# VectorE makes a head's link factors before its C multiplication

## The chip, the cores and the metric

The kernel runs on one core of one Trainium2 chip. The metric is the device time of one launch in microseconds, as the median of several runs. The profile is one further execution, traced by the hardware; its times are in us from the start of its span unless they are marked ns.

## The reference

The input x holds 8 batches of 512 channels by 32 by 32 tokens. Two blocks follow each other, each with a residual.

```python
x = x + _L0_conv_ref(_gn(x), ...)           # selective scan block
x = x + _L1_conv_ref(_gn(x), weight, bias)  # 1x1 convolution
```

The first block projects 512 channels to 3 x 512 (scan input, residual, gate), runs a depthwise convolution of width 3 along the 1024 tokens, makes dt, B and C of 2 heads by a small projection, permutes the tokens of each head, and scans them with a state of 8 per channel:

```python
def step(h, inp):
    dA_t, dB_t, x_t, C_t = inp
    h = dA_t[:, :, None, :] * h + dB_t[:, :, None, :] * x_t[..., None]
    y_t = jnp.einsum('bhds,bhs->bhd', h, C_t)
    return (h, y_t)
```

The result is put back in token order, multiplied with the gate, added to the residual and projected once more.

## The kernel before

The five engines run one program each and meet at semaphores. Every engine goes through the same stages by `step(i, a0, a, b, c)`: in stage i batch a = i is projected and convolved, batch b = i - 1 is scanned, batch c = i - 2 is gated, projected and finished, and the norm of batch a0 = i + 1 is made. Stages 0 to 2 and the last three are written out, stages 3 to 6 are a loop, so batches b = 2 to 5 are scanned in the loop. Each stage is `front`, `mix`, `tail`, `fin`. In stage 1 there is a scan (b = 0) but no batch c; in stage 8 the scan of the last batch (b = 7) stands beside c = 6.

`mix` is where the change lies. It runs two halves n = 0, 1; half n scans head n of batch b and gates token half n of batch c, in eight slots. A slot first takes a step of the scan and then one piece of batch c (`mixing`):

- slots 0 to 3 of `mixing`: TensorE makes gate, turned y and residual for one of four channel blocks (L594 to L596 and L739), ScalarE applies silu, VectorE makes `u` with a multiplication (L1407) and an addition (L1410).
- slots 4 to 7 of `mixing`: TensorE's out projection (L750), which needs all four blocks of `u`; ScalarE's silu; VectorE's addition to x and the statistics (L1418, L1420).

The scan steps stand by `STEP_AT` in slots 1 to 4, and the output step in slot 6 of the first half, or, for the second head, among the transposes of `tail`. In the last batch the first head's steps come two slots later (slots 3 to 6, output in slot 7), and both heads' outputs lie in `mix`. I count the 16 heads as 0 to 15 in order of time: head 2b + h.

- step 0: ScalarE makes the decays (L922) and, for both heads at once, the link exponentials (L928). VectorE makes `w_end` (L1347) and `v_in` (L1351), GpSimd spreads them to `w_own` and `v_own` (L1567).
- step 1: VectorE waits for `w_end`, multiplies the decays by the C factors (`times_c`, two halves, L1332) and by dt times B (L1362).
- step 2: VectorE sums over the states (L1367), makes `m_blk` (tile `wide`, L1371) and then the three link factors `link_t` (L1378). TensorE makes the chunk sums (L684) and turns `v_own` (L692); ScalarE copies both out of PSUM (`s_sb` L934, `vt` L942).
- step 3: TensorE waits for the three link factors and multiplies them with the chunk sums (L702 to L704); ScalarE copies the result (`h_sb`, L949).
- output step: TensorE waits for `m_blk`, `vt` and `h_sb` and makes the head's output in four groups (`scan_out`, L721, L722), VectorE adds the skip (`add_skip`, L1390).

Each engine works strictly in the order of its program. On VectorE the piece of batch c of the same slot comes right behind the scan step; on TensorE too. `repeat_c` on the SP queue loads the C factors of a batch's second head once the `times_c` of its first head is done, and GpSimd's scatter of the next batch's rows waits for both.

Of the kernel before, what the change touches and what calls it, by code (L numbers as in the profile page):

```python
# [26 lines left out]
ALU = mybir.AluOpType  # L27
# [3 lines left out]
P = 128  # L31
# [6 lines left out]
S = 8  # L38
Q = 32
CT = P // Q  # L40
NCH = N // Q
CJ = P // S
NJ = NCH // CJ
GJ = G // NJ
# [64 lines left out]
B_SUM, B_VT, B_H, B_Y, B_USES = 0, 1, 2, 3, 7  # L109
P_F, P_D, P_L, P_USES = 0, 1, 2, 3  # L110
# [4 lines left out]
def build(nc, t):  # L115
    with ExitStack() as ctx:
        def sb(name, shape, dt=F32):
            return ctx.enter_context(nc.sbuf_tensor(name, shape, dt))
# [4 lines left out]
        def sem(name):  # L123
            return ctx.enter_context(nc.semaphore(name))

        def after(eng, semaphore, value):

            if not (isinstance(value, int) and value <= 0):
                eng.wait_ge(semaphore, value)
# [22 lines left out]
        def k(name):  # L152
            lo, hi = CONST[name]
            return cst[:, lo:hi]
# [6 lines left out]
        chain = k("chain").rearrange("p (a g s c) -> p a g s c", a=2, g=GJ, s=S)  # L161
# [23 lines left out]
        link = sb("link", [P, NH, NJ, NCH])  # L185
        link_t = sb("link_t", [P, 3, GJ, S, CT])
# [89 lines left out]
        b_ready = sem("b_ready")  # L276
        b_out = [sem(f"b_out{n}") for n in range(B_BANKS)]
        p_ready = sem("p_ready")
        p_out = sem("p_out")
# [31 lines left out]
        s_link = sem("s_link")  # L311
# [91 lines left out]
        def p_scan(b):  # L403

            return 1 + P_NORM + P_NORM * (b + 1) + P_USES * b
# [653 lines left out]
        def _(dve):  # L1059
            V = nc.vector  # L1060
# [80 lines left out]
            def weight_abs(w):  # L1141

                dve.wait_ge(s_w[w], 16)
                V.tensor_reduce(w_max[:, w:w + 1], w_stage[w], AX.XY, ALU.max, apply_absolute_value=True).then_inc(s_wmax, 1)

            def weight_diag(w):

                dve.wait_ge(s_cst, 16)
                dve.wait_ge(s_wmax, w + 1)
                V.tensor_scalar(w_diag[:, w, :], ident, w_max[:, w:w + 1], None, ALU.mult).then_inc(s_wdg, 1)  # L1150

            def weight_scale(w):

                dve.wait_ge(s_wall, 3 if w else 1)
                V.tensor_reduce(w_in[:, w:w + 1], b_ps[1][:, (w + 1) * P:(w + 2) * P], AX.X, ALU.max).then_inc(s_war, 1)
                dve.wait_ge(s_war, w + 1)
                V.tensor_scalar(w_back[:, w:w + 1], w_in[:, w:w + 1], 1e-30, 1.0 / WMAX, ALU.max, ALU.mult).then_inc(s_wsc, 1)
                dve.wait_ge(s_wsc, w * 3 + 1)
                V.reciprocal(w_in[:, w:w + 1], w_back[:, w:w + 1]).then_inc(s_wsc, 2)

            def split_weights(w):

                dve.wait_ge(s_whi, w + 1)
                V.scalar_tensor_tensor(w_split[w][1], w_stage[w], w_in[:, w:w + 1], w_split[w][0], ALU.mult, ALU.subtract).then_inc(s_wlo, 1)
# [161 lines left out]
            def times_c(b, h):  # L1326

                dve.wait_ge(s_crep[h], (b + 1) * CT * 16)
                part = decay[:, :, :].rearrange("p s (g q) -> p s g q", g=G)
                c_all = c_rep[:, :].rearrange("p (q g s) -> p s g q", q=Q, g=G)  # L1330
                for g in range(0, G, G // 2):
                    ins = V.tensor_tensor(part[:, :, g:g + G // 2, :], part[:, :, g:g + G // 2, :], c_all[:, :, g:g + G // 2, :], ALU.mult)  # L1332
                ins.then_inc(s_ctime, 1)

            def scan_step(b, h, step):
                hb = b * NH + h
                if step == 0:
                    if isinstance(b, int) and hb == 0:
                        for w in (1, 2):
                            weight_abs(w)  # L1340
                            weight_diag(w)
                    if isinstance(b, int) and hb == 1:
                        split_weights(1)
                    dve.wait_ge(s_dec, (hb + 1) * S)
                    dve.wait_ge(s_dt, (b + 1) * DT_STEPS)
                    after(dve, s_wown, hb)
                    V.tensor_tensor(w_end[:, :, :], decay[:, :, :].rearrange("p s (g q) -> p s g q", g=G)[:, :, :, Q - 1],  # L1347
                                    dtb[:, h, :, :], ALU.mult).then_inc(s_wend, 1)

                    dve.wait_ge(s_vexp, b + 1)  # L1350
                    V.tensor_tensor(v_in[:, h, :, :], v_in[:, h, :, :], xp[:, h, :, DH + 1 + S:ROW].rearrange("p g s -> p s g"),  # L1351
                                    ALU.mult).then_inc(s_vin, 1)
                    if isinstance(b, int) and hb == 0:
                        weight_scale(1)
                        weight_scale(2)

                elif step == 1:
                    dve.wait_ge(s_wend, hb + 1)
                    times_c(b, h)
                    dve.wait_ge(s_ctime, hb + 1)  # L1360
                    part = decay[:, :, :].rearrange("p s (g q) -> p (s g) q", g=G)
                    V.tensor_tensor(part, part, dtb[:, h, :, :].rearrange("p s g -> p (s g)").unsqueeze(2).broadcast_to((P, S * G, Q)),  # L1362
                                    ALU.mult).then_inc(s_mul, 1)
                elif step == 2:
                    dve.wait_ge(s_mul, hb * MUL + 1)
                    m_sum = d_rhs[:, h, :, :]
                    V.tensor_reduce(m_sum.rearrange("p g q -> p (g q)"), decay[:, :, :].rearrange("p s n -> p n s"),  # L1367
                                    AX.X, ALU.add).then_inc(s_mul, 1)
                    dve.wait_ge(s_mul, (hb + 1) * MUL)

                    V.tensor_tensor(m_blk[:, :, :, :], m_sum.unsqueeze(2).broadcast_to((P, G, CT, Q)),  # L1371
                                    upto_t.rearrange("p (c q) -> p c q", c=CT).unsqueeze(1).broadcast_to((P, G, CT, Q)),
                                    ALU.mult).then_inc(s_mblk, 1)

                    dve.wait_ge(p_out, p_scan(b) + P_USES)
                    after(dve, b_ready, (hb - 1) * B_USES + B_H + 1)
                    for a, (j0, j1, mask) in enumerate(((0, 0, 0), (0, 1, 1), (1, 1, 0))):
                        V.tensor_tensor(link_t[:, a, :, :, :],  # L1378
                                        link[:, h, j0, j1 * CJ:(j1 + 1) * CJ].rearrange("p (g c) -> p g c", g=GJ).unsqueeze(2).broadcast_to((P, GJ, S, CT)),
                                        chain[:, mask, :, :, :], ALU.mult).then_inc(s_link, 1)  # L1380
                elif step == LAST_STEP:
                    for q in range(G // 2):
                        add_skip(b, h, q)

            def add_skip(b, h, q):

                hb = b * NH + h
                use = B_Y + q
                dve.wait_ge(b_ready, hb * B_USES + use + 1)
                V.scalar_tensor_tensor(xp[:, h, 2 * q:2 * q + 2, 0:DH], xp[:, h, 2 * q:2 * q + 2, 0:DH], skip[:, h:h + 1],  # L1390
                                       b_ps[use % B_BANKS][:, :].rearrange("p (g d) -> p g d", g=2),
                                       ALU.mult, ALU.add).then_inc(b_out[use % B_BANKS], 1)
# [87 lines left out]
            def prologue():  # L1480
# [18 lines left out]
                for kt in range(KT):  # L1499
                    split_xa(0, kt)  # L1500

            run(dve, prologue, front, mixer(scan_step, mixing, late, norm_stats), tail, fin)


# [167 lines left out]
```

## Time and profile before

| | |
|---|---|
| median of 3 runs | 1505.11 us (1502.96 to 1506.11) |
| the profiled execution's own time | 1498.8 us |
| its span | 1497.0 us |
| mean granted clock of TensorE | 0.927 of full |
| busy, TensorE / VectorE / ScalarE / GpSimd | 83% / 55% / 48% / 28% |

The span runs from the first to the last instruction of the trace; 1.8 us of the execution lie around it. Busy shares are means over stages with different limits, so they say who is worth watching, not what a given wait costs.

### The profile page before, as it was taken

The numbers are of one execution on the slowest core, as the hardware profiler recorded it, in microseconds if no ns is written. First come the engines' busy times: TensorE is split into PE (matmuls) and PEld (weight loads), VectorE is DVE, ScalarE is ACT, GpSimd is POOL, SyncE is SP. The second block draws the span as 40 slices with busy tenths as digits, with TensorE's granted clock in tenths as the row PEclk, the third lists the DMA queues.
The fourth block names the chain that finished last, engine by engine and source line by source line (L and its number), as shares of the span: only waits on it lengthen the run. The fifth ranks groups of instructions, "written<-read, shape, count | busy, mean of one in ns | idle before, by whom it ended". The sixth has DMA issues, their size and how long they took to land. (4 is left out here: it accounts for less than half of the span.)

```text
span 1497.0 us, 15958 instructions
## 1 busy us (share of the span) xinstructions
PE 1243.2 (83%) x5395; PEld 628.8 (42%) x5395; DVE 822.0 (55%) x1238; ACT 715.3 (48%) x978; POOL 421.7 (28%) x450
## 2 busy tenths in 40 slices
PE   1754475899999898899989998989889988896997
PEld 0322242455445354445445453545345443452443
DVE  5885755556573756556563646555563543454233
ACT  3343344544673376355653377246553464325224
POOL 0050155202712072204720082205520162005200
PEclk9966688999999999999999999999999998997998
DMA  6114227200841046201831065202731073101002
GB/s 246 58 61 146 56 91 227 57 28 19 274 111 56 1 158 216 74 11 64 281 71 41 0 206 167 84 0 83 263 77 38 8 247 94 55 28 56 29 0 85
DMA packets 83168, 144.80 MB, mean 97 GB/s; under 512 B 25504, under 2 KB 58288, under 8 KB 80944
## 3 DMA queue, kind: packets, MB, share of 16 engines
q1 hardware_dynamic: 69392, 109.45, 23.3%
q0 software_dynamic: 12288, 34.68, 7.0%
q8 instruction: 27, 0.44, 0.1%
q10 hardware_dynamic: 1440, 0.05, 0.1%
q14 instruction: 21, 0.17, 0.0%
HBM read 92.18 MB, written 51.98 MB: 96 GB/s over the span
## 5 line engine op out<-in xcount | busy, mean ns | idle before, releaser
L750 PE MATMUL c_ps<-u_xs,out_w 128*128 128x512 f32 x512 | 229.9, 604 | 7.5 <-DVE u_xs L1410 7.5
L594 PE MATMUL c_ps<-xn,in_w 128*128 128x512 f16 x448 | 173.2, 387 | 25.0 <-ACT gt L966 23.2
L595 PE MATMUL c_ps<-xn,in_w 128*128 128x512 f16 x448 | 173.3, 387 | 0.0
L596 PE MATMUL c_ps<-xn,in_w 128*128 128x512 f16 x448 | 173.1, 386 | 0.0
L985 ACT ACTIVATE rt<-c_ps,out_b 128x512 f32<-128x512 f32 x64 | 44.0, 687 | 243.2 <-PE c_ps L750 243.2
L1599 POOL DMA_INDIRECT rows<-rows_sb,idx_a x128 | 145.0, 1133 | 33.6 <-issue 28.9
L594 PE MATMUL a_ps<-decay,in_w 128*128 128x512 f16 x256 | 104.7, 409 | 59.7 <-ACT u_xs L900 43.7
L750 PEld LDWEIGHTS c_ps<-u_xs,out_w 128*128 128x128 f32 x512 | 98.8, 195 | 125.0 <-issue 113.6
L1539 POOL DMA_INDIRECT yg<-y_rows,idx_c x128 | 138.9, 1085 | 37.8 <-issue 37.2
L1567 POOL TENSOR_TENSOR w_own<-w_end,cst 128x256 f32<-128x256 f32 x16 | 13.4, 840 | 425.1 <-DVE w_end L1347 425.1
L1518 POOL TENSOR_TENSOR rs<-gv,cst 128x4 f32<-128x4 f32 (+1 forms) x11 | 15.0, 1364 | 389.7 <-DVE gv L1206 389.7
L1418 DVE TENSOR_TENSOR x<-x,rt 128x512 f32<-128x512 f32 x56 | 38.8, 693 | 145.4 <-ACT rt L985 145.4
L595 PE MATMUL a_ps<-wide,in_w 128*128 128x512 f16 x256 | 104.2, 407 | 0.0
L596 PE MATMUL a_ps<-decay,in_w 128*128 128x512 f16 x256 | 103.9, 406 | 0.0
L1407 DVE TENSOR_TENSOR u_xs<-c_ps,gt 128x512 f32<-128x512 f32 x64 | 44.0, 688 | 93.4 <-ACT gt L969 86.2
L594 PE MATMUL c_ps<-xn,last_w 128*128 128x512 f16 x224 | 85.9, 384 | 4.7 <-DVE xn L1452 4.7
L966 ACT ACTIVATE gt<-c_ps,in_b,w_back 128x512 f32<-128x512 f32 x64 | 49.7, 776 | 79.6 <-PE c_ps L596 79.4
L974 ACT ACTIVATE rt<-c_ps,in_b,w_back 128x512 f32<-128x512 f32 x64 | 49.6, 774 | 77.7 <-PE c_ps L596 77.6
L595 PE MATMUL c_ps<-xn,last_w 128*128 128x512 f16 x224 | 86.1, 384 | 0.0
L596 PE MATMUL c_ps<-xn,last_w 128*128 128x512 f16 x224 | 86.0, 384 | 0.0
L721 PE MATMUL b_ps<-xp,wide 128*128 128x256 f32 x256 | 81.7, 403 | 0.9 <-ACT h_sb L949 0.9
L722 PE MATMUL b_ps<-h_sb,vt 128*128 128x256 f32 x256 | 79.8, 394 | 0.0
(215 smaller groups left out, 2352.9 us busy)
## 6 DMA issues: line engine op xcount, KB each, us to landing
xp<-rows SPq DMA_DIRECT2D x16, 1092.0 KB, 7.3
xa<-in_x SPq DMA_DIRECT2D x8, 2048.0 KB, 10.6
rows_sb<-c_rows SPq DMA_DIRECT2D x64, 256.0 KB, 4.5
y_rows<-xp SPq DMA_DIRECT2D x16, 1024.0 KB, 4.6
x<-in_x SPq DMA_DIRECT2D x28, 512.0 KB, 5.0
out<-x SPq DMA_DIRECT2D x28, 512.0 KB, 3.0
xn<-in_in_w SPq DMA_DIRECT2D x1, 2048.0 KB, 7.6
rows<-rows_sb,idx_a POOLq DMA_INDIRECT x128
```

What stands on the lines that cost most here:

```text
L594: nc.tensor.matmul(out, w[:, 0, kt, cols], hi[kt], start=kt == 0, stop=False)
L595: nc.tensor.matmul(out, w[:, 0, kt, cols], lo[kt], start=False, stop=False)
L596: mm = nc.tensor.matmul(out, w[:, 1, kt, cols], hi[kt], start=False, stop=kt == KT - 1)
L721: nc.tensor.matmul(yp, m_blk[:, g, :, :].rearrange("p c q -> p (c q)"), xp[:, h, g, 0:DH], start=True, stop=False)
L722: mm = nc.tensor.matmul(yp, vt[:, g, :], h_sb[:, g // GJ, :], start=False, stop=True)
L750: mm = nc.tensor.matmul(c_ps[c_bank(c, use)][:, :], out_w[:, kt, m * P:(m + 1) * P], u[:, kt, :], start=kt == 0, stop=kt == KT - 1)
L966: nc.scalar.activation(gt[:, m % 2, :], c_ps[c_bank(c, use)][:, :], ACT.Silu, bias=in_b[:, 2 * KT + m:2 * KT + m + 1], scale=w_back[:, 1:2 ...
L974: nc.scalar.activation(rt[:, m % 2, :], c_ps[c_bank(c, use)][:, :], ACT.Silu, bias=in_b[:, KT + m:KT + m + 1], scale=w_back[:, 1:2]).then_ ...
L985: nc.scalar.activation(rt[:, m % 2, :], c_ps[c_bank(c, use)][:, :], ACT.Silu, bias=out_b[:, m:m + 1]).then_inc(c_out[c_bank(c, use)], 1)
L1407: V.tensor_tensor(u[:, m, :], c_ps[c_bank(c, use)][:, :], gt[:, m % 2, :], ALU.mult).then_inc(c_out[c_bank(c, use)], 1)
L1539: nc.gpsimd.indirect_dma_start(out=yg[:, gg, h * DH:(h + 1) * DH], out_offset=None, in_=t["y_rows"][:, :], in_offset=bass.IndirectOffsetOn ...
L1599: nc.gpsimd.indirect_dma_start(out=t["rows"][:, :], out_offset=bass.IndirectOffsetOnAxis(ap=idx_a[:, h * G + g:h * G + g + 1], axis=0), in ...
```

## The change

VectorE's step 1 gets, in front of everything, what ended its step 2: the wait for the link exponentials (`p_out`), the wait for the previous head's link product, and the three multiplications that make `link_t`. Nothing else is moved, and no other engine's program changes.

```diff
                 elif step == 1:
+                    dve.wait_ge(p_out, p_scan(b) + P_USES)
+                    after(dve, b_ready, (hb - 1) * B_USES + B_H + 1)
+                    for a, (j0, j1, mask) in enumerate(((0, 0, 0), (0, 1, 1), (1, 1, 0))):
+                        V.tensor_tensor(link_t[:, a, :, :, :],
+                                        link[:, h, j0, j1 * CJ:(j1 + 1) * CJ].rearrange("p (g c) -> p g c", g=GJ).unsqueeze(2).broadcast_to((P, GJ, S, CT)),
+                                        chain[:, mask, :, :, :], ALU.mult).then_inc(s_link, 1)
                     dve.wait_ge(s_wend, hb + 1)
                     times_c(b, h)
...
-                    dve.wait_ge(p_out, p_scan(b) + P_USES)
-                    after(dve, b_ready, (hb - 1) * B_USES + B_H + 1)
-                    for a, (j0, j1, mask) in enumerate(((0, 0, 0), (0, 1, 1), (1, 1, 0))):
-                        V.tensor_tensor(link_t[:, a, :, :, :],
-                                        link[:, h, j0, j1 * CJ:(j1 + 1) * CJ].rearrange("p (g c) -> p g c", g=GJ).unsqueeze(2).broadcast_to((P, GJ, S, CT)),
-                                        chain[:, mask, :, :, :], ALU.mult).then_inc(s_link, 1)
```

## Rows read from the trace of the kernel before

**Rows 1.** The page, busy us, share of the span, instructions of TensorE.

```profile
PE 1243.2 (83%) x5395; PEld 628.8 (42%) x5395; DVE 822.0 (55%) x1238; ACT 715.3 (48%) x978; POOL 421.7 (28%) x450
```

**Rows 2.** Waits of TensorE: total us, times, longest us.

```profile
PE b_ps L702 <- DVE link_t L1378: 40.5, 16, 9.5
```

**Rows 3.** Timeline of VectorE, head 4: start, us, instruction, idle before and releaser.

```profile
439.39 3.84 DVE L1332 TENSOR_TENSOR decay<-decay,rows_sb 128x1024 f32<-128x1024 f32 x2
...
445.47 0.69 DVE L1407 TENSOR_TENSOR u_xs<-c_ps,gt 128x512 f32<-128x512 f32 x1
...
451.81 0.69 DVE L1378 TENSOR_TENSOR link_t<-link,cst 128x128 f32<-128x128 f32 x3
...
453.30 0.69 DVE L1410 TENSOR_TENSOR u_xs<-u_xs,rt 128x512 f32<-128x512 f32 x1 [0.19 <-DVE u_xs L1407]
```

**Rows 4.** Timeline of TensorE, head 4.

```profile
446.85 0.60 PE L739 MATMUL c_ps<-cst,yg 128*128 128x128 f32 x4
...
452.75 0.67 PE L702 MATMUL b_ps<-s_sb,link_t 128*128 128x256 f32 x2 [2.71 <-DVE link_t L1378]
...
454.12 7.13 PE L750 MATMUL c_ps<-u_xs,out_w 128*128 128x512 f32 x16
```

**Rows 5.** Timeline of TensorE, head 8.

```profile
782.69 1.13 PE L702 MATMUL b_ps<-s_sb,link_t 128*128 128x256 f32 x2 [2.70 <-DVE link_t L1378]
...
785.32 4.89 PE L750 MATMUL c_ps<-u_xs,out_w 128*128 128x512 f32 x10
```

**Rows 6.** Timeline of VectorE, batch 0 (heads 0 and 1).

```profile
148.85 3.81 DVE L1332 TENSOR_TENSOR decay<-decay,rows_sb 128x1024 f32<-128x1024 f32 x2
...
158.68 1.23 DVE L1371 TENSOR_TENSOR wide<-d_rhs,cst 128x1024 f32<-128x1024 f32 x1
...
190.75 4.84 DVE L1175 BATCH_NORM_STATS2 bn<-xa 128x6 f32<-128x512 f32 x8
...
195.75 0.30 DVE L1189 BATCH_NORM_AGGREGATE mv<-bn 128x2 f32<-128x12 f32 x3
```

**Rows 7.** Timeline of TensorE, batch 0.

```profile
160.56 1.22 PE L702 MATMUL b_ps<-s_sb,link_t 128*128 128x256 f32 x2 [9.49 <-DVE link_t L1378]
...
164.38 1.19 PE L721 MATMUL b_ps<-xp,wide 128*128 128x256 f32 x2 [0.89 <-ACT h_sb L949]
...
172.46 0.60 PE L721 MATMUL b_ps<-xp,wide 128*128 128x256 f32 x2
172.90 0.59 PE L722 MATMUL b_ps<-h_sb,vt 128*128 128x256 f32 x2
...
190.89 1.22 PE L702 MATMUL b_ps<-s_sb,link_t 128*128 128x256 f32 x2 [4.36 <-DVE link_t L1378]
...
198.24 0.39 PE L612 MATMUL p_ps<-mv,cst 128*128 128x4 f32 x2
```

**Rows 8.** Timeline of ScalarE, head 0.

```profile
144.47 0.49 ACT L928 ACTIVATE link<-p_ps,a_col 128x64 f32<-128x64 f32 x2
150.51 0.60 ACT L934 ACTIVATE s_sb<-b_ps 128x512 f32<-128x512 f32 x1 [5.55 <-PE b_ps L684]
...
152.72 3.71 ACT L849 ACTIVATE in_w<-xn,w_in 128x4096 f16<-128x4096 f32 x1
```

**Rows 9.** Timeline of GpSimd, head 1.

```profile
178.92 4.24 POOL L1567 TENSOR_TENSOR w_own<-w_end,cst 128x256 f32<-128x256 f32 x1 [30.92 <-DVE w_end L1347]
```

**Rows 10.** Timeline of TensorE, head 14.

```profile
1265.36 6.42 PE L750 MATMUL c_ps<-u_xs,out_w 128*128 128x512 f32 x8 [4.10 <-DVE u_xs L1410]
...
1272.99 3.60 PE L750 MATMUL c_ps<-u_xs,out_w 128*128 128x512 f32 x8
1279.50 0.70 PE L702 MATMUL b_ps<-s_sb,link_t 128*128 128x256 f32 x2 [2.91 <-DVE link_t L1378]
...
1280.90 3.60 PE L750 MATMUL c_ps<-u_xs,out_w 128*128 128x512 f32 x8
```

**Rows 11.** Timeline of VectorE, head 14.

```profile
1272.60 0.69 DVE L1418 TENSOR_TENSOR xa<-xa,rt 128x512 f32<-128x512 f32 x1 [1.27 <-ACT rt L985]
...
1277.61 1.23 DVE L1371 TENSOR_TENSOR wide<-d_rhs,cst 128x1024 f32<-128x1024 f32 x1
```

## The prediction

> **What bounds the kernel now.** I read the page first: TensorE is busy for 83% of the span and nobody else comes near [rows 1]. So a microsecond in which TensorE stands still is worth looking at, and the table of its waits names the one that the change aims at: sixteen waits for the link factors, 40.5 us together, the longest 9.5 [rows 2]. Taking 40.5 us for the gain would be wrong, because a wait that ends earlier is worth only the distance to the next thing that is late. That distance differs by stage, so I went to the timelines of TensorE and VectorE, head by head, and looked at what TensorE does behind L704. There are three kinds of head: the thirteen in which batch c runs beside the scan (2 to 13 and 15), the two of batch 0 without a batch c, and head 14, whose steps are two slots late. The reader is to see in each group which instruction of which engine follows the link product.
>
> **The thirteen heads beside batch c: nothing.** Head 4 shows it. VectorE goes without a stop from the C multiplication at 439.39 to the last addition for u, which starts at 453.30 and ends at 453.99; the link factors, 0.69 us for the three, start at 451.81, and the multiplication for u follows 0.61 us later [rows 3]. TensorE waits 2.71 us for the links, spends 452.75 to 454.12 on their product, and then begins the out projection L750, which needs that same u [rows 4]. Moved to 439.39, the links make everything up to m_blk 0.61 us later and what stands behind m_blk not at all: u still ends at 453.99. TensorE does the link product at once and waits the same time one place later, for u. Gain: 454.12 - 453.99 = 0.13 us less about 0.1 us from a release to the matmul, hence nothing. I count 0 for all thirteen.
>
> The 0.61 us do reach three places. The multiplication of the third u block moves from 445.47 (end 446.16) to an end at 446.77, and it frees the bank that L739 at 446.85 takes: it still fits, and a miss of a tenth would fall into TensorE's later wait. m_blk is needed only behind the 7.13 us of L750 [rows 4]. The end of the C multiplication lets SP load the other head's C factors, and that head multiplies by them some 50 us later. Cost 0 for each.
>
> Head 8 is different in the rows and, I think, not in the sum: there the link product takes 785.32 - 782.69 = 2.63 us instead of 1.37 us [rows 5], so TensorE ran it at 1.2 GHz, and L750 starts 1.4 us behind u (VectorE's rows repeat head 4's). After the change the idle time lies between link product and L750, so the low stretch would lie on L750 instead. Four of the thirteen heads (2, 8, 11 and part of 10) are like that. Lower end 0, upper end the four distances, 1.4 + 1.4 + 1.4 + 0.3 = 4.5 us; I take 0, as the idle time itself stays.
>
> **Batch 0, head 0.** Here nothing of batch c follows. The link exponentials are done at 144.96 and the chunk sums are copied at 151.1 [rows 8]; with the links made at 148.85, in front of the C multiplication, TensorE can start the link product at about 151.2 instead of 160.56. h_sb then waits for ScalarE's weight split, until 156.4 [rows 8], and is there at 157. Next late is m_blk: 158.68 + 1.23 + 0.61 = 160.52 [rows 6]. So the output step starts at 160.6 instead of 164.38 [rows 7], 3.8 us sooner. Does it also end 3.8 us sooner? Before, its start was slow: its 16 rows at the full pace of 0.43 each (172.46 to 172.90) would take 7.1 us, and it took 173.5 - 164.4 = 9.1, although the link product had run just ahead of it. After the change TensorE stands for 6 us ahead of it. The nearest row is L750 at 1265.36 behind 4.10 us of idle: 6.42 us where the same eight take 3.60 [rows 10], 2.8 us lost instead of 2.0. So 3.8 - 0.8 = 3.0 us. Ends: 3.8 if nothing more is lost; 1.9 if the whole of the slow time from 160.56 to 164.38 now falls on the output step, at half speed.
>
> **Batch 0, head 1.** VectorE's chain behind the output step (skip additions, weight split, w_end, scan) starts 3.0 us sooner, and within it the link move is neutral: the statistics that follow at 190.75 follow m_blk instead of the links. Before, TensorE waited 4.36 us for the links, then ran the link product and the dt, B, C projection without a gap into L612 at 198.24 [rows 7]. L612 needs the statistics, ready at 196.05 [rows 6]. TensorE's 7.35 us from 190.89 to 198.24 now begin when v_own is turned, at about 184, and end at 191.4; the statistics come at 193.05. So L612 starts at 193.1: 5.1 us sooner, 3.0 of head 0 and 2.1 of head 1. Everything of the tail (transposes, rows, scatter, the next stage) hangs on that, so I carry the 5.1 us to the end. GpSimd's spreading of w_own took 4.24 us here, as it ran beside the C multiplication [rows 9]; the links now stand beside it as well, up to 0.6 us more for it, hidden by the 1.6 us that TensorE is ahead of the statistics. If instead VectorE is the one held up, by the 0.6 us, the gain is 4.5. Ends for batch 0: 1.9 + 2.1 - 0.6 = 3.4 and 3.8 + 2.1 = 5.9 us.
>
> The Trainium skill, page "SBUF — State Buffer", section "Who interferes with whom", has it that a VectorE instruction with two SBUF inputs and a GpSimd instruction that reads SBUF exclude each other for a whole instruction, and whoever issues first goes first. The trace agrees in head 1 with its 4.24 us; by that rule more VectorE work right behind w_end speaks against the change, and by it batch 0 would give 4.5 us where GpSimd goes first and 5.1 where VectorE does.
>
> **Head 14.** The link product stands between the second and the third block of L750. TensorE idles 2.91 us ahead of it, 1276.6 to 1279.50 [rows 10]. All of u was there long before, so with the links made at 1265.23 the product and the third block simply close up: 1280.90 becomes 1277.9, 3.0 us sooner. VectorE's 0.61 us vanish in the 1.27 us that it waits for ScalarE ahead of 1272.60, so m_blk stays at 1278.84 [rows 11], while the output step that needs it comes at about 1281.3, behind the third block's 3.60 us. From there TensorE runs on into head 15 with its data in place. Gain 3.0 us; ends 2.9 (the idle time alone) and 3.1.
>
> **New waits.** Step 1 now begins with the wait for the link exponentials. In head 0 they were done 3.9 us ahead (144.96 against 148.85); in the other batches ScalarE makes them right behind the decays that release w_end, and VectorE spends the time until the C multiplication waiting for the gate. Second heads find them done. Queued behind it would be the C multiplication and u; I cost it 0.
>
> **The sum.** 0 + 5.1 + 3.0 = 8.1 us, with ends 3.4 + 2.9 = 6.3 and 5.9 + 3.1 + 4.5 = 13.5. The profiled execution took 1498.8 us, 1497.0 of them span, and would take 1490.7. It lies 6.3 us below the median of the runs; the difference is taken from the median: 1505.1 - 8.1 = 1497.0 us.
>
> **Rivals.**
> 1. Transfers swallow batch 0. The rows of batch 1 are scattered, loaded and waited for in stage 2; were that chain tied to something other than the tail, 5.1 us would go and 3.0 stay: 1502.1. Against: the scatter starts from the tail's rows, which hang on L612.
> 2. Nothing arrives: the final stage also waits for its y rows, or the waits move everywhere as in head 4. 1505.1. For: thirteen of sixteen heads do that.
> 3. The four slow link products are not paid back on L750, as the product now runs right behind full-speed matmuls: 4.5 us more, 1492.5. For: L750 at 785.32 took little more than its full pace. Against: the idle time is as long.
> 4. Slower, by TensorE's clock. In all thirteen heads TensorE now idles straight ahead of L750. In four, the product behind that idle time ran at 1.2 GHz, for about 1.5 us each with the first matmuls of L750. If the nine others fell too: 9 x 1.5 - 8.1 = 5.4 us slower, 1510.5. It turns slower by the measurable bound from eight of the nine. Against: heads 4 and 8 idle alike (2.71 and 2.70), one is slow and one isn't, and the idle time grows nowhere.
>
> [...]
>
> **How the numbers follow.** Forecast 0.56; rival 1 0.13, rival 2 0.10, rival 3 0.12, rival 4 0.09. 0.2%, 3.0 us, is about what a measurement of this kernel can tell from no change. Faster: 0.56 + 0.12 + half of rival 1 = 0.74; same: 0.10 + the other half = 0.17; slower 0.09. The range of 1491.5 to 1504.0 holds forecast, rival 3 and rival 1 and leaves out rivals 2 and 4 (0.19).
>
> **What would show it.** Right: no wait of L702 for the links in any head; waits of L750 for u of 2.6 or 1 us in their place; the output step of head 0 at 160.6; L612 at about 193; no idle time ahead of L702 in head 14, and L750's third block 3.0 us sooner behind the second. Wrong: L612 still 7 us behind its L702, or released by w_own; the stage-2 wait for the rows growing by 5 us; more heads with L750 at half pace than four.

## The result and the profile after

The changed kernel took 1485.76 us (median of 4 runs, 1484.03 to 1490.3), the kernel before on the same chip 1504.03 (1500.89 to 1506.11): ratio 0.9885, interval 0.9855 to 0.9914. Two later comparisons gave 0.9916 (0.9892 to 0.9939) and 0.9909 (0.9884 to 0.9933), that is 12.6 and 13.7 us. The forecast said 8.1 us and 1497.0: the direction held, the size did not, and the time lies below the range.

On the page of the changed kernel TensorE is busy 12.0 us less than before [rows 1], with the same number of instructions. A move on VectorE gives TensorE no less to do, so these instructions ran faster: the mean granted clock of the profiled execution is 0.941, before 0.927.

```profile
PE 1231.2 (83%) x5395; PEld 624.1 (42%) x5395; DVE 825.9 (56%) x1238; ACT 715.8 (48%) x978; POOL 412.5 (28%) x450
```

TensorE's waits (us in total, times, longest): L702's 40.5 us for the links [rows 2] are gone, and L750's waits for u have grown, from 7.5 us in the kernel before

```profile
PE c_ps L750 <- DVE u_xs L1410: 7.5, 3, 4.1
```

to 40.1 us in the changed one:

```profile
PE c_ps L750 <- DVE u_xs L1410: 40.1, 16, 4.1
...
PE b_ps L721 <- DVE wide L1377: 6.4, 1, 6.4
...
PE b_ps L702 <- ACT s_sb L934: 0.4, 2, 0.2
```

L702's waits in the thirteen heads made up 23.7 us (40.5 less the 9.5, 4.4 and 2.9 of heads 0, 1 and 14), and L750 waits 32.6 us more than before. So the idle time did not only move. The first heads wait as long as they did, 2.4 to 2.8 us. The second heads waited 0.7 to 1.1 us in five of six and now wait 2.5 to 2.7: their gate work ran with a granted clock of 0.83 in those five and runs at full clock now, so TensorE is through with it sooner.

Batch 0 on TensorE. Code ahead of head 0 that is the same in both kernels ran 1.27 us faster in this execution (`w_end` of head 0 at 145.22 instead of 146.49), so 1.27 has to be added to each start to compare with [rows 7]. The link product has left the place ahead of the output step; the output step begins at 159.31, behind 6.42 us of idle time for m_blk, and L612 now waits 7.76 us for the statistics where it stood behind TensorE's own work before:

```profile
149.99 1.19 PE L702 MATMUL b_ps<-s_sb,link_t 128*128 128x256 f32 x2 [0.19 <-ACT s_sb L934]
...
159.31 1.22 PE L721 MATMUL b_ps<-xp,wide 128*128 128x256 f32 x2 [6.42 <-DVE wide L1377]
...
167.74 0.59 PE L722 MATMUL b_ps<-h_sb,vt 128*128 128x256 f32 x2
...
177.38 1.19 PE L702 MATMUL b_ps<-s_sb,link_t 128*128 128x256 f32 x2 [0.25 <-ACT s_sb L934]
...
191.60 0.59 PE L612 MATMUL p_ps<-mv,cst 128*128 128x4 f32 x2 [7.76 <-DVE mv L1189]
```

Batch 0 on VectorE (the links are L1361 now, m_blk is L1377; head 0 needs 0.68 us for the links, head 1 needs 1.52):

```profile
147.56 0.68 DVE L1361 TENSOR_TENSOR link_t<-link,cst 128x128 f32<-128x128 f32 x3
148.16 3.82 DVE L1332 TENSOR_TENSOR decay<-decay,rows_sb 128x1024 f32<-128x1024 f32 x2
...
158.03 1.23 DVE L1377 TENSOR_TENSOR wide<-d_rhs,cst 128x1024 f32<-128x1024 f32 x1
...
173.77 1.52 DVE L1361 TENSOR_TENSOR link_t<-link,cst 128x128 f32<-128x128 f32 x3
175.22 3.81 DVE L1332 TENSOR_TENSOR decay<-decay,rows_sb 128x1024 f32<-128x1024 f32 x2
...
191.25 0.30 DVE L1189 BATCH_NORM_AGGREGATE mv<-bn 128x2 f32<-128x12 f32 x3
```

and on GpSimd beside them, where w_own took 4.24 us before [rows 9]:

```profile
173.76 0.77 POOL L1567 TENSOR_TENSOR w_own<-w_end,cst 128x256 f32<-128x256 f32 x1 [27.02 <-DVE w_end L1347]
```

In a later execution of the same kernel (e12, below) it is the other way round: VectorE's links are quick, and w_own takes 4.84 us.

```profile
176.12 0.69 DVE L1361 TENSOR_TENSOR link_t<-link,cst 128x128 f32<-128x128 f32 x3
...
176.11 4.84 POOL L1567 TENSOR_TENSOR w_own<-w_end,cst 128x256 f32<-128x256 f32 x1 [27.33 <-DVE w_end L1347]
```

Heads beside batch c on TensorE: head 4, head 8 (which was slow before, [rows 5]) and head 2. The link product runs at once and at full pace in each; L750 waits 2.5 to 2.8 us for u. Its 16 take 7.13 us in heads 4 and 8 and 8.83 in head 2, where a stretch of low clock lies on them:

```profile
443.75 0.59 PE L702 MATMUL b_ps<-s_sb,link_t 128*128 128x256 f32 x2
...
447.97 7.13 PE L750 MATMUL c_ps<-u_xs,out_w 128*128 128x512 f32 x16 [2.77 <-DVE u_xs L1410]
...
774.50 0.59 PE L702 MATMUL b_ps<-s_sb,link_t 128*128 128x256 f32 x2
...
778.72 7.13 PE L750 MATMUL c_ps<-u_xs,out_w 128*128 128x512 f32 x16 [2.76 <-DVE u_xs L1410]
...
282.26 8.83 PE L750 MATMUL c_ps<-u_xs,out_w 128*128 128x512 f32 x16 [2.50 <-DVE u_xs L1410]
```

Head 14 on TensorE, without idle time between the blocks (compare [rows 10]):

```profile
1264.19 3.60 PE L750 MATMUL c_ps<-u_xs,out_w 128*128 128x512 f32 x8
1267.63 0.59 PE L702 MATMUL b_ps<-s_sb,link_t 128*128 128x256 f32 x2
...
1268.92 3.60 PE L750 MATMUL c_ps<-u_xs,out_w 128*128 128x512 f32 x8
```

**Where the time went in the traces.** The starts of `w_end` (VectorE) and of L702 and L750 (TensorE) cut each trace into parts. "Batch 0" runs from w_end of head 0 to that of head 2, "beside" from head 2 to head 14, "head 14" from there to head 15. Two sums stand within "beside", over heads 2 to 13: from w_end to L750, and what the link product took beyond 1.37 us, its time at full pace (only where L702 runs straight into L750). The runs e1 to e12 are described in the next section.

| us | batch 0 | beside | w_end to L750 | link product beyond 1.37 | head 14 |
|---|---|---|---|---|---|
| before, first trace | 124.0 | 990.1 | 232.6 | 4.2 (heads 2, 8, 10, 11) | 45.4 |
| before again (e8) | 122.4 | 997.6 | 235.4 | 7.0 (six heads) | 45.4 |
| early in batch 0 only (e2) | 117.4 | 992.9 | 232.7 | 4.3 (four heads) | 45.5 |
| early in head 14 only (e4) | 122.2 | 990.5 | 232.8 | 4.5 (four heads) | 42.2 |
| early in batch 0 and head 14 only (e10) | 118.9 | 1001.8 | 236.9 | 8.4 (six heads, two more in part) | 42.2 |
| after, first trace | 117.9 | 988.6 | 228.6 | 0 | 42.3 |
| after again (e1) | 118.9 | 988.1 | 228.6 | 0 | 42.5 |
| early in the thirteen heads only (e3) | 123.8 | 993.0 | 228.6 | 0 | 45.7 |
| after again (e12) | 119.1 | 991.3 | 228.7 | 0 | 42.4 |
| after with shifted idle times (e11) | 118.2 | 999.5 | 228.3 | 0 | 42.2 |
| after, sum behind u (e5) | 118.6 | 963.9 | 206.5 | 0 | 42.5 |

With the links late in the thirteen heads (before, e8, e2, e4, e10), "w_end to L750" is 232.6 to 236.9; with the links early (after, e1, e3, e12) it is 228.6 or 228.7. The difference is the slow link products: 4.0, 6.8 and 8.3 us in before, e8 and e10, beside 4.2, 7.0 and 8.4 in the next column. Heads whose link product was fast take the same time in both orders (about 19.2 us a first head, 19.0 a second one). So the waits of the thirteen heads were worth nothing, as forecast, but the pace of the product behind them was worth 4 to 8 us up to L750. Not all of it arrives at the end of the stage, because L750 itself is slow more often: over the same nine traces its busy time grows from 231.5 to 234.2 us in the mean. In the first pair "beside" falls by 1.5 us only (990.1 to 988.6), and between e10 and e12 by 10.5; the means, 994.6 and 990.3, lie 4.3 us apart.

### The profile page after: what moved, and what is told of

It is laid out like the page before. It is cut to its first block and busy times, and to the rows that moved or that the text cites. A ratio compares the mean times of both kernels' runs of the same rounds, so it can differ in the third digit from the quotient of the medians.

```text
span 1484.9 us, 15958 instructions
## 1 busy us (share of the span) xinstructions
PE 1231.2 (83%) x5395; PEld 624.1 (42%) x5395; DVE 825.9 (56%) x1238; ACT 715.8 (48%) x978; POOL 412.5 (28%) x450
## 5 line engine op out<-in xcount | busy, mean ns | idle before, releaser
L750 PE MATMUL c_ps<-u_xs,out_w 128*128 128x512 f32 x512 | 233.3, 612 | 40.1 <-DVE u_xs L1410 40.1
L594 PE MATMUL c_ps<-xn,in_w 128*128 128x512 f16 x448 | 170.0, 379 | 25.1 <-ACT gt L966 23.1
L595 PE MATMUL c_ps<-xn,in_w 128*128 128x512 f16 x448 | 169.8, 379 | 0.0
L596 PE MATMUL c_ps<-xn,in_w 128*128 128x512 f16 x448 | 169.8, 379 | 0.0
L750 PEld LDWEIGHTS c_ps<-u_xs,out_w 128*128 128x128 f32 x512 | 98.8, 196 | 162.1 <-issue 127.4
L594 PE MATMUL a_ps<-decay,in_w 128*128 128x512 f16 x256 | 104.0, 406 | 53.8 <-ACT u_xs L900 37.6
L1567 POOL TENSOR_TENSOR w_own<-w_end,cst 128x256 f32<-128x256 f32 x16 | 10.0, 623 | 413.4 <-DVE w_end L1347 413.4
L594 PE MATMUL c_ps<-xn,last_w 128*128 128x512 f16 x224 | 86.0, 384 | 4.6 <-DVE xn L1452 4.6
L721 PE MATMUL b_ps<-xp,wide 128*128 128x256 f32 x256 | 81.0, 400 | 6.4 <-DVE wide L1377 6.4
L722 PE MATMUL b_ps<-h_sb,vt 128*128 128x256 f32 x256 | 80.7, 398 | 0.0
```

Of the source, the lines that this page charges most:

```text
L594: nc.tensor.matmul(out, w[:, 0, kt, cols], hi[kt], start=kt == 0, stop=False)
L595: nc.tensor.matmul(out, w[:, 0, kt, cols], lo[kt], start=False, stop=False)
L596: mm = nc.tensor.matmul(out, w[:, 1, kt, cols], hi[kt], start=False, stop=kt == KT - 1)
L721: nc.tensor.matmul(yp, m_blk[:, g, :, :].rearrange("p c q -> p (c q)"), xp[:, h, g, 0:DH], start=True, stop=False)
L722: mm = nc.tensor.matmul(yp, vt[:, g, :], h_sb[:, g // GJ, :], start=False, stop=True)
L750: mm = nc.tensor.matmul(c_ps[c_bank(c, use)][:, :], out_w[:, kt, m * P:(m + 1) * P], u[:, kt, :], start=kt == 0, stop=kt == KT - 1)
```

## The experiments

Each kernel is compared with the kernel before on the same chip, whose medians were 1503.91 (e1 to e4), 1502.39 (e5 to e8) and 1501.75 us (e9 to e12). What a kernel saves, in us, is the ratio's distance from 1 times this median.

**Which heads give it?** e1 is the changed kernel; the other three make the links early in some heads only, by a condition around the moved lines and its opposite at the old place.

> The changed kernel once more, in more rounds. Theory A (only batch 0 and head 14 gain, the rest of the 18 us is the chance of the clock in a few executions): the distance to the kernel before shrinks toward 9 us, the ratio toward 0.994. Theory B (the thirteen heads beside batch c gain as well, through fewer or better hidden stretches at 1.2 GHz): it stays at 16 to 19 us, ratio 0.988 to 0.989, with a granted clock of about 0.94 in every run.

```diff
 # e2, VectorE step 1 (at the old place: if not (...))
+                    if isinstance(b, int) and b == 0:
```

> Only heads 0 and 1 (batch 0) make their links ahead of the C multiplication. Both theories: 5 to 6 us faster than before, 1498 us, ratio 0.996.

```diff
 # e3
+                    if not (isinstance(b, int) and b == 0) and not (last_batch(b) and h == 0):
```

> Only the thirteen heads that run beside a batch c (2 to 13 and 15) make their links early. Theory A: 0, within 3 us of before. Theory B: 7 to 10 us faster, 1494 to 1497 us, ratio about 0.994, and a granted clock above that of before by about 0.01.

```diff
 # e4
+                    if last_batch(b) and h == 0:
```

> Only head 14 makes its links early. Both theories: 3 us faster than before, ratio 0.998; in its trace the third block of L750 follows the second by 1.4 us more than the eight matmuls take, without idle time.

Measured:

| | us | ratio (interval) | saved | mean clock |
|---|---|---|---|---|
| e1, all | 1490.47 | 0.9916 (0.9892 to 0.9939) | 12.6 | 0.938 |
| e2, batch 0 | 1496.34 | 0.9956 (0.9937 to 0.9976) | 6.6 | 0.928 |
| e3, thirteen heads | 1498.6 | 0.9954 (0.9934 to 0.9973) | 6.9 | 0.936 |
| e4, head 14 | 1501.14 | 0.9984 (0.997 to 0.9999) | 2.4 | 0.923 |

The runs of before on this chip had a mean clock of 0.924. The thirteen heads, costed at 0, are as large as batch 0; and they are the only part that raises the clock by much. e1 lies between what the two theories expected (9 us, and 16 to 19); e3's 6.9 us is outside theory A's 3 and just short of theory B's 7 to 10. The three parts add up to 15.9 us, e1 gave 12.6, which the intervals allow (some 3 us each way).

**Is it the clock, and was the first trace typical?** e10 takes the two counted parts without the thirteen heads; e12 (the changed kernel) ran beside it on the same chip, and e8 is the kernel before once more, for a second trace.

> The kernel before once more, for a second trace of it. Theory B: low stretches again at the gate wait of the second heads and at the link product of first heads, 18 to 20 of them from head 2 to head 14, against 11 after the change; if their number or place is chance, another pattern. Time within 3 us of 1504 us.

> Links early in batch 0 and head 14 only, late in the thirteen heads beside batch c: 6 + 3 = 9 us faster than before, 1494 us. Theory B: 4 to 7 us slower than the change in all heads, with the granted clock of before. Theory A: the same time as the change in all heads.

> The changed kernel a third time, beside the others of this call: ratio to before 0.989 to 0.992, 12 to 17 us; its low stretches again 11 or so from head 2 to head 14, none at a gate wait of a second head.

e8: 1504.8 us, ratio 1.0012 (0.9997 to 1.0027), as it should be. e10: 1496.1, ratio 0.9956 (0.9939 to 0.9973), 6.6 us saved where 9 were expected and the prediction's sum has 8.1; clock 0.925. e12: 1488.42, ratio 0.9909 (0.9884 to 0.9933), clock 0.939. Between these two only the order in the thirteen heads differs: 7.7 us, a little more than theory B expected (4 to 7). From head 2 to head 14 the granted clock falls to its lower level 23 times in e8 and 13 times in e12, in the first traces of the two kernels 19 and 11 times. So the number varies between executions, and the order of the two kernels stays. The timeline of TensorE in e8, heads 5 and 8: the link product takes 2.69 and 2.70 us behind 2.7 us of idle time (the second row is cut off at 512 us).

```profile
504.64 1.19 PE L702 MATMUL b_ps<-s_sb,link_t 128*128 128x256 f32 x2 [2.71 <-DVE link_t L1378]
507.33 5.20 PE L750 MATMUL c_ps<-u_xs,out_w 128*128 128x512 f32 x11
...
788.11 1.19 PE L702 MATMUL b_ps<-s_sb,link_t 128*128 128x256 f32 x2 [2.73 <-DVE link_t L1378]
...
790.81 7.26 PE L750 MATMUL c_ps<-u_xs,out_w 128*128 128x512 f32 x16
```

The same by windows (us, TensorE busy and its instructions, granted clock as a share of full, DMA share, GB/s): heads 4, 6 and 8, from 15 to 27 us behind w_end, first e8, then the changed kernel. TensorE is busy for the same time, but the clock is 0.86 against 1.00, and the window holds 22 matmuls against 27 or 28. In heads 6 and 8 the low stretch lies on the link product and runs on into L750; in head 4 the product still takes 1.43 us and the stretch lies on L750, so the low clock was on L750 in places before the change, too.

```profile
449.20:461.20 12.00, 9.28 (x22) 0.86 0.30 87
617.67:629.67 12.00, 9.24 (x22) 0.86 0.29 87
785.25:797.25 12.00, 9.27 (x22) 0.86 0.29 87
```

```profile
443.69:455.69 12.00, 9.23 (x28) 1.00 0.30 87
607.40:619.40 12.00, 9.24 (x27) 1.00 0.30 87
774.45:786.45 12.00, 9.24 (x27) 1.00 0.29 87
```

The first trace, on which the forecast rests, has the low clock in this place of three first heads only (2, 8, 10), and its clock, 0.927, is the top of what before's runs showed on the chip of e1 to e4 (0.920 to 0.927). Its four slow products lie at the low end of what the later traces with that order show (4.3 and 4.5 us in e2 and e4, 7.0 in e8, 8.4 in e10).

**Does the idle time make the clock fall?** e6 keeps the old order and fills the wait ahead of the link product with matmuls whose results the product overwrites. e7 does the same in the new order, ahead of L750's wait for u.

```diff
 # e6, TensorE, scan step 3
-                    pe.wait_ge(s_link, (hb + 1) * 3)
...
+                    if not (isinstance(b, int) and b in (0, NB - 1)):
+                        for _f in range(3 if h else 8):
+                            nc.tensor.matmul(hp[:, :], in_w[:, 0, 0, 0:P], in_w[:, 0, 0, 0:HALF], start=True, stop=True)
+                    pe.wait_ge(s_link, (hb + 1) * 3)
```

> The kernel before, with idle time of TensorE ahead of the link product filled by matmuls whose result is overwritten: eight in a first head (1.7 of 2.7 us), three in a second (0.65 us), in batches 1 to 6. No work of the kernel is left out. Theory B (the thirteen heads gain because their idle time no longer throws the clock): the slow link products of heads 2, 8, 10 and 11 disappear and the time falls by 4 to 7 us against before, to 1497 to 1500 us, with a granted clock higher by 0.01. Theory A (the clock has no part): 0, or slower by what the fillers overrun, 0 to 3 us.

```diff
 # e7, TensorE, ahead of the wait of L750 for u
+                    if m == 0 and not ends(c):
+                        after(pe, *c_free(c, use))
+                        for _f in range(8):
+                            nc.tensor.matmul(c_ps[c_bank(c, use)][:, :], in_w[:, 0, 0, 0:P], in_w[:, 0, 0, 0:HALF], start=True, stop=True)
```

> The changed kernel, with idle time of TensorE ahead of the first block of L750 filled by eight such matmuls (1.7 of 2.5 to 2.8 us). Theory B: two or three low stretches at L750 (heads 2, 12, 13) go, 2 to 4 us faster than the changed kernel, about 1484 us. Theory A: no gain, 0 to 3 us slower.

e6: 1500.88, ratio 0.9984 (0.9971 to 0.9997), 2.4 us where theory B expected 4 to 7; clock 0.932, of before's runs on this chip 0.925. The slow products vanish from the first heads, where eight fillers leave 0.80 us of idle time, and turn up in the second ones (5, 7, 9 and 11), behind 1.9 us. Head 4 and head 5 on TensorE (the product's lines are L705 to L707 in this kernel):

```profile
452.24 0.70 PE L705 MATMUL b_ps<-s_sb,link_t 128*128 128x256 f32 x2 [0.80 <-DVE link_t L1381]
...
503.25 1.00 PE L705 MATMUL b_ps<-s_sb,link_t 128*128 128x256 f32 x2 [1.92 <-DVE link_t L1381]
504.05 1.06 PE L706 MATMUL b_ps<-s_sb,link_t 128*128 128x256 f32 x2
```

e7: 1486.25, ratio 0.9885 (0.9863 to 0.9906), not told apart from the changed kernel's, so the 2 to 4 us that theory B expected aren't shown. No low stretch is left on L750 of heads 2 to 13. But from L750 of the second heads to the next w_end, the tails of six stages, its trace takes 569.9 us, where those of the changed kernel take 564.6, 564.2 and 565.7 (first trace, e1, e12). In these runs, then, filling one idle time did away with the low clock there, and low stretches turned up somewhere else; what counts is what lies in the new place. As e6 gained little, it doesn't show by itself that the slow products cost what the table gives for them; that rests on e3, on e10 against e12, and on the traces.

**Length or place?** e11 fills no wait of the changed kernel; it puts six overwritten matmuls, 1.3 us, between the first two blocks of L750 in the first heads, so that everything from there on, the second head first, comes 1.3 us later.

```diff
 # e11, TensorE, between two blocks of L750
+                    if m == 1 and n == 0 and not ends(c):
+                        for _f in range(6):
+                            nc.tensor.matmul(c_ps[c_bank(c, use)][:, :], in_w[:, 0, 0, 0:P], in_w[:, 0, 0, 0:HALF], start=True, stop=True)
```

> The changed kernel with six overwritten matmuls (1.3 us) between the first and the second block of L750 in the first heads of batches 1 to 6. The idle times keep their lengths, but the gate wait of the second head stands 1.3 us further from the u wait of the first, nearly as before the change. If the places of the idle times relative to each other decide where the clock falls, the low stretches at the gate waits of the second heads come back (none of six after the change, five or six of six before) and the time grows by 6 x 1.3 = 7.8 us and some 4 us more. If only the lengths decide, they stay away and it is 7.8 us.

e11: 1496.91, ratio 0.9968 (0.9955 to 0.9981); 8.5 us above e12, of which the fillers themselves are 6 x 1.3 = 7.8. By the time alone this is what was expected if only the lengths decide. By the places it is the other case: the clock is 0.931 instead of 0.939, and the low stretch at the gate wait (L594) of the second heads, which both traces of before have in five of six and the changed kernel's three in none, is back in all six. By windows, heads 5 and 7, from 2 to 12 us behind w_end: before, after, e11.

```profile
488.10:498.10 10.00, 9.88 (x52) 0.83 0.00 0
652.31:662.31 10.00, 9.89 (x52) 0.83 0.00 0
```

```profile
481.95:491.95 10.00, 9.88 (x60) 1.00 0.00 0
645.65:655.65 10.00, 9.88 (x60) 1.00 0.00 0
```

```profile
485.93:495.93 10.00, 9.89 (x52) 0.83 0.00 0
652.94:662.94 10.00, 9.88 (x52) 0.83 0.00 0
```

These stretches cost next to nothing: w_end to L750 stays at 228.3, since a slower gate only shortens the wait for u that follows (1.05 us in head 5 instead of 2.69). The 4 us more that were expected with them don't show. So, as far as this run tells, where a low stretch falls depends on when the idle times come, and not on their length alone: the first heads' wait for u is as long as in the changed kernel (2.77 us in head 4). And a low stretch costs only where no wait follows to swallow it. Behind the old link product nothing does, and behind L750 nothing does either (from L750 of a first head to the next w_end it is 33.7 us where L750 is slow in heads 2 and 12 of after, else 32.0).

**What makes u late?** e9 puts the links between the two possible places: behind the C multiplication, ahead of the sum.

```diff
 # e9, VectorE: the six moved lines stand here
                 elif step == 2:
+                    dve.wait_ge(p_out, p_scan(b) + P_USES)
...
```

> The three link factors at the head of VectorE's step 2, ahead of the sum over the states, instead of ahead of the C multiplication. If only the sum and m_blk (4.9 us) in front of them mattered, the time is that of the changed kernel within 3 us, 1486 to 1491 us: head 0 loses nothing (m_blk is what is late there), head 1 0.4 us, head 14 nothing. If being ahead of the C multiplication matters, batch 0 gives 2 us or more less.

1491.7 us, 3.3 above e12, ratio 0.9931 (0.9909 to 0.9954); w_end to L750 228.2. The interval overlaps e12's; it isn't shown that the place ahead of the C multiplication is better than this one. As e9 saves 10.4 us of e12's 13.7, most of the gain comes with either place, and what counts for it is that the links no longer stand behind the 4.9 us of sum and m_blk.

e5 goes on from there: VectorE's sum and m_blk, which nobody needs before the output step, go from step 2 to step 3, that is from the place ahead of the fourth and last block of u to the one behind it (the expectation calls it the third), but not in head 14.

```diff
 # e5, VectorE, on top of the changed kernel
-                elif step == 2:
+                elif step == (2 if last_batch(b) and h == 0 else 3):
```

> The changed kernel, with VectorE's sum over the states and m_blk moved one slot further back, behind the third u (not in head 14). If what TensorE waits for in the thirteen heads beside batch c is now VectorE's queue ahead of the last u, as the prediction has it, the waits of L750 for u fall from 40 us to under 10 us and the time by 13 x 2.2 = 25 to 30 us against the changed kernel, to about 1460 us. If the idle time ahead of L750 has another cause, nothing moves.

1460.0, ratio 0.972 (0.9701 to 0.9739): 42 us off the kernel before, some 29 more than the change, the best version of the study. TensorE's waits for u fall from 40.1 to 12.8 us (under 10 were expected), and in head 4 L750 begins 1.91 us behind L702 instead of 4.22. The waits and the timelines of TensorE and VectorE, head 4:

```profile
PE c_ps L750 <- DVE u_xs L1410: 12.8, 16, 4.1
```

```profile
439.60 0.59 PE L702 MATMUL b_ps<-s_sb,link_t 128*128 128x256 f32 x2
...
441.51 7.13 PE L750 MATMUL c_ps<-u_xs,out_w 128*128 128x512 f32 x16 [0.45 <-DVE u_xs L1410]
448.47 0.59 PE L721 MATMUL b_ps<-xp,wide 128*128 128x256 f32 x2
```

```profile
440.68 0.69 DVE L1410 TENSOR_TENSOR u_xs<-u_xs,rt 128x512 f32<-128x512 f32 x1 [1.82 <-ACT rt L974]
441.29 3.67 DVE L1373 TENSOR_REDUCE d_rhs<-decay 128x256 f32<-128x2048 f32 x1
445.00 1.22 DVE L1377 TENSOR_TENSOR wide<-d_rhs,cst 128x1024 f32<-128x1024 f32 x1
```

m_blk is done at 446.2, and the output step that needs it begins at 448.47 behind L750.

## Why the prediction was wrong in its size

**The step that failed is the term of the thirteen heads beside batch c**: "I take 0, as the idle time itself stays". It had the low clock stay with the idle time, so that what the link product saves would be lost again on L750. The idle time did stay, and grew in the second heads: every L750 of heads 2 to 13 waits 2.5 to 2.8 us for u, where 2.6 or 1 us was forecast. So the wait itself gave nothing. The low clock moved to L750 only in part. In the first trace of after it lies on L750 in heads 2, 12 and 13, in e12 in five heads (2, 6, 7, 12, 13), and the link product is fast in all. Over the nine traces (five with the links late, four with them early) the way from w_end to L750 is 5.4 us shorter, L750 takes 2.8 us more, and "beside" as a whole is 4.3 us shorter; the 1.7 us that are left lie in the rest of the stages and aren't explained. By the times the term measured 5.3 us (medians of before and e3) to 7.7 us (e10 against e12). The upper end, 4.5, was too low as well, because the four slow products of one execution were taken for the kernel's; e8 and e10 show six with 7.0 and 8.4 us.

**The step from the profile to the median** failed with it. The profiled execution lay 6.3 us below the median, and the difference was moved to the median unchanged. But the changed kernel's profiled execution lay 1.0 us above its median. The spans of the first two traces differ by 12.1 us: 1.3 ahead of head 0, 6.1 in batch 0, 1.5 beside batch c and 3.1 in head 14. The rest of the 18.3 us between the medians is the place of the two profiled executions among their runs. What an ordinary execution has more than the first one is, in part, the slow products that the change takes away: 7.0 us of them in e8 against 4.2.

**Batch 0: 5.1 forecast, 4.7 measured** in the traces (the mean of four without the early links there, 123.1, less that of five with them, 118.4), 6.6 by the time of e2. The output step was to begin at 160.6; with the offset of 1.27 it begins at 160.58. L612 was to come at 193.1; it comes at 192.87. In this pair two errors inside cancel. The output step's slow start cost no more than before: its last L722 begins 8.43 us behind its first L721, before 8.52 [rows 7], where 0.8 us more had been allowed. So it ends 3.9 us sooner instead of 3.0 (172.90 - 167.74 - 1.27). Head 1 then gave 1.5 instead of 2.1, because VectorE was held up by 1.52 - 0.68 = 0.84 us in its links, while GpSimd made w_own in 0.77 us instead of 4.24.

Both errors hang on the execution. In e4 and e8 the old output step took 6.6 us instead of 8.5, and the new one took 8.4 to 8.9 in all five traces, so over the traces head 0 gave 2.6 us. And in e12 GpSimd is the one held up: its w_own takes 4.84 us, 0.6 more than before, VectorE's links 0.69. From w_end of head 1 to L612 it is 17.54 us there, 18.17 in the first trace of after and 19.65 in before's, so head 1 gives 2.1 us in the one case and 1.5 in the other. The prediction had priced both: 0.6 us more for GpSimd, hidden, or 4.5 us instead of 5.1 if VectorE is held up. Of the traces with early links in batch 0, after, e1 and e2 have VectorE held up, and e5, e7, e10, e11 and e12 GpSimd.

The Trainium skill, page "SBUF — State Buffer", section "Who interferes with whom", has it that the one that issues first gets the shared ports for a whole instruction and the other blocks. The traces agree in that one of the two gives way each time, GpSimd in e12 and VectorE in the first trace of after. The kernel is the same, so its text doesn't settle which one; the two instructions start within 0.01 us of each other in both traces.

**Head 14: 3.0 forecast, 3.1 measured** in the traces (45.36 to 42.28), 2.4 by e4. No idle time is left ahead of L702 there, and VectorE's wait for ScalarE absorbed the links (0.76 us left of 1.27 [rows 11]). **New waits: 0**, and none appears for the link exponentials.

**The rivals.** The third comes nearest: the slow link products are not paid back, or not in full. Its price of 4.5 us came from the first trace alone. The first and the second fall, as batch 0 and head 14 arrive nearly in full. The fourth, more low clock on L750 in nine heads, falls too: it counted on a low stretch ahead of or on L750 in at least twelve of the thirteen heads, and three and five have one. The five of e12 are more than the four that the prediction had named as a sign of being wrong, and the kernel is faster all the same.

The Trainium skill, page "TensorE: Matmul & The Clock Gate", section "HAM oscillation — how this bites in real kernels", tells of a kernel in which a wait for data stands ahead of each burst of matmuls and each burst begins on the low clock. The waits there are longer than those here. Behind the twelve waits of 2.5 to 2.8 us ahead of L750 three are slow in the first trace of after and five in e12, so at this length the wait by itself doesn't tell.

**What stays open** is why the low stretches fall just where they do. e6, e7 and e11 show that they move when idle times are filled or shifted; they don't give a rule that would have foretold the place. Nor does the old order fix it: at the gate wait of the second heads e4 has six low stretches, before, e8 and e2 five, e10 three, and where the gate is fast there, the link product behind it is slow. The 18.3 us between the medians of the first comparison (17.3 by its ratio) against 12.6 and 13.7 later are not explained beyond this, that all three intervals hold the ratios from 0.9892 to 0.9914.

## What to carry to other kernels

When a wait moves, ask twice: what is late next, and what runs right behind the wait. A short product behind an idle time may run at half pace, and that is lost unless another wait follows to swallow it. Judge the clock from several executions of the kernel before, not from one, and if the profiled one is faster than the median, look whether the change touches what makes it so. And once the next thing that is late has a name, move what delays that: here one line (the sum behind u) gave about 29 us more where the change itself gave 13.

## What the runs showed that was not expected

- The granted clock goes to its lower level (1.2 of 2.4 GHz) in short stretches that often sit in the same place stage after stage: at the gate wait of the second heads in five of six in both traces of before and in none of three after. Putting 1.3 us of matmuls ahead of the second heads brought all six back (e11).
- Behind a wait of 1.9 us the product ran at about half pace (e6, head 5), and behind 2.77 us at full pace (after, head 4).
- GpSimd's w_own of head 1 took 0.77 us in three executions and 4.84 us in five, beside the same three short VectorE instructions, which took 1.52 us and 0.69. Which engine gave way was worth 0.6 us.
